# Cross-attention and FFN on eight cores: the FFN's first three tiles batch by batch, LN2 of batch 0 ahead of Wo of batch 1

## Chip, cores and metric

The kernel runs on the 8 cores of one Trainium2 chip. Every core has two of the 16 sequences and a copy of the weights, and no core speaks to another. The metric is the device time in microseconds (us) of the slowest core.

## What is computed

Cut from the reference. `x` is 16 x 100 x 512, the context 16 x 361 x 512, 16 query heads over 4 key heads of 32, hidden width 2048.

```python
def ternary_quant(w_fp32, g=64):
    w = w_fp32.astype(jnp.bfloat16)
    w_g = w.reshape(-1, g)
    scale = jnp.clip(jnp.mean(jnp.abs(w_g), axis=-1, keepdims=True), 1e-08, None)
    q = jnp.clip(jnp.round(w_g / scale), -1, 1)
    w_hat = (q * scale).reshape(w.shape)
    return w + jax.lax.stop_gradient(w_hat - w)
...
x = x + xattn(_layernorm(x), ctx, ctx, mask, Wq, Wk, Wv, Wo)     # softmax(QK/sqrt(dh) + alibi, mask) V Wo
z = _layernorm(x)                                                # "LN2" in this text
gate, up = jnp.split(z @ ternary_quant(w_gate_up).T, 2, axis=-1)
h = jax.nn.silu(gate) * up
x = x + rms_norm(h) @ ternary_quant(w_proj).T
```

## The kernel before

Everything is written out by hand, engine by engine, with semaphores; there is no scheduler. The order in each engine's program is the order in which it runs.

Two streams of work are woven together. One is attention, LN2 and the FFN. The other makes the ternary weights: the FFN weights are 24 units of 128x1024, and each unit goes through a chain over all engines. ScalarE takes 2|w| (`size_to`, L343). TensorE sums it over groups of 64 with a block matrix (`quant_to` on PE, L747, two products of 512 columns into the two banks of `ps_scale`). ScalarE copies the sums out as the scale (L352). VectorE then works in steps, six to a unit and five of them with an instruction: `guard` (L496), `above` (L504), `keep` (L511), `signed` (L475) and `less` (L483). GpSimd issues a DMA that adds the result to the weight in place (`add`, L272); for the last two units VectorE adds instead (`ready`, L489). `ps_scale` holds one unit, so the next unit's sums wait for the scale copy of the one before. Six units are in flight (`RING`), and `above` of a unit waits for the DMA of the unit six before it.

Tables of numbers say how far each engine's part of this chain has to be at each named point of the other stream: `DVE_AT` and `DVE_FFN` in steps, `SIZE_AT`/`SCALE_AT` (and `_FFN`) in units on ScalarE, `PE_AT`, `PE_ROWS`, `PE_COLS`, `PE_PV` and `PE_FFN` in units on TensorE, `FETCH_AT`/`FETCH_WITH` for the raw weight loads on GpSimd's DMA queue, `RSTD_WITH` and `SQUARES_WITH` for what GpSimd does between two `add`s.

The other stream, by its stages on TensorE (B = 2 batches):

- products of Wq, Wk and Wv (L754, `keys`, `values`).
- "row" stage: `select_to` builds the operands of a head group (L816), ScalarE copies them out (L379, L381), `rows` makes the scores of two heads (L841, 16 of them), VectorE takes their maxima (`maxima`, L618). After half a batch `turn_maxima` (L849) turns them, `split_maxima` (L624 to L628) splits them, and a DMA puts them back. In the same loop `cols` (L865) makes transposed scores, ScalarE takes exp (L387), `attend` (L879) multiplies by V.
- `turn_sums` (L888), `reciprocals` (L634), `spread` (L897), `attended` (L640): the division by the sums, batch by batch.
- `project(b)`: the product with Wo (L754, from `wo_s`, 8 records), then on VectorE `residual` (L645), `statistics`, `aggregate`, on GpSimd `rstd_of` (L287, L290), on VectorE `z_of` (L542).
- `turn(k)` (L760) turns the normalised rows; ScalarE's `z_high` (L396) and VectorE's `z_low` (L649) split them into two fp16 parts in `z2T` (part of `ctx_s`).
- the FFN: `gate_up(m)` is one of 16 tiles (32 matmuls in the trace are two tiles; 16 are one), each matmul with 128 columns of weights against 200 tokens, from `z2T`. ScalarE takes silu (L439), VectorE `hidden` (L705), ScalarE `high` and `square` (L444, L449), VectorE `low` (L711), and `down(j)` (L1003) multiplies by the second weights. `gate_up(m)` writes one of three PSUM banks, so tile m waits for `hidden(m - 3)`.

In the kernel before, both `turn`s of LN2 stand behind both projects, and the first tile waits for both batches:

```python
            for b in range(B):
                turn(B + b, 7 - b)
            quant_to(PE_AT["zt"])
            ...
                if m == 0:
                    pe.wait_ge(zl_done, B)
```

Of the kernel before, what the change touches and what calls it, by code (L numbers as in the profile page):

```python
# [52 lines left out]
SUMS_OUT = 17  # L53

# [18 lines left out]
SCALE_AT = {"z0": 0, "z1": 2, "q": 2, "k0": 3, "v0": 3, "k1": 5, "v1": 5, "s2": 5, "s3": 6, "s4": 6, "s5": 6, "s6": 7,
            "s7": 9, "cols": 9, "e3": 11, "e7": 11, "e11": 12, "e15": 13, "e19": 13, "pv0": 13, "pv1": 17, "zh": 17}
SIZE_FFN = [20, 21, 21, 22, 22, 23, 24, 24, 24, 24, 24, 24, 24, 24, 24, 24]
SCALE_FFN = [17, 17, 17, 18, 19, 20, 20, 21, 22, 22, 23, 24, 24, 24, 24, 24]
PE_AT = {"z0": 0, "z1": 1, "qa": 1, "q": 1, "k0": 2, "v0": 2, "k1": 4, "v1": 5, "cols": 7, "sums0": 10, "a0": 11,
         "a1": 11, "s0": 11, "a2": 11, "sums1": 13, "w0": 14, "s1": 15, "w1": 17, "zt": 17}
PE_ROWS = [6, 6, 6, 6, 6, 7, 8, 8, 8, 8]
PE_COLS = [9, 9, 9, 10, 11, 12, 12, 12, 12, 12, 11, 11]  # L80
PE_PV = [4, 13, 13]
PE_FFN = [16, 18, 18, 18, 18, 19, 20, 21, 22, 22, 23, 24, 24, 24, 24, 24]
FETCH_AT = {"start": 0, "z": 2, "wq": 2, "wk": 2, "c0": 0, "wv": 6, "c1": 7}
FETCH_WITH = [8, 12, 12, 12, 12, 12, 12, 12, 12, 12, 12, 12, 12, 12, 12, 12, 12, 12, 12, 12, 12, 12]
# [12 lines left out]
def xattn_ffn(nc, x, ctxT, mask, wq, wk, wv, wo, w_all, qaux, kaux, kcol, out):  # L97
    with ExitStack() as ctx:
# [229 lines left out]
        def _(act):  # L328
# [102 lines left out]
            for b in range(B):  # L431
                z_high(b)
# [31 lines left out]
        def _(dve):  # L464
# [223 lines left out]
            quant_to(DVE_AT["x0"])  # L688
            residual(1)
# [44 lines left out]
        def _(pe):  # L734
# [345 lines left out]
```

## Time and profile before

| | |
|---|---|
| time, median of 3 runs (lowest to highest) | 147.4 us (146.62 to 147.47) |
| the profiled execution: its own time / span of its slowest core | 147.62 / 145.9 us |
| PE busy in the span | 115.3 us (79%) |
| DVE | 110.5 us (76%) |
| ACT | 84.7 us (58%) |
| POOL | 40.2 us (28%) |
| chain that ended last | PE 57%, ACT 16%, DVE 13%, DMA 6% |

All times in the trace are in us from the start of the span of core 6, the slowest core, unless another core is named. The page cuts the span into 40 slices of 3.65 us. The line PEclk gives the TensorE clock that was granted, in tenths of full speed. A busy PE is not PE at its peak: at half clock the same product is busy twice as long. Matmul ends are modelled, so what a stream of them costs is read from the start of one group to the start of the next.

### The profile page before, as it was taken

How to read it: one execution, taken by the hardware profiler on the slowest of the kernel's cores; microseconds unless marked ns; L12 is line 12 of the kernel's file. 1: busy time of each engine (PE TensorE's matmuls, PEld its weight loads, DVE VectorE, ACT ScalarE, POOL GpSimd, SP SyncE). 2: the span in 40 equal slices, each digit the busy share in tenths (PEclk: the TensorE clock that was granted, in tenths of full speed). 3: DMA queues.
4: the chain of work that ended last, by engine and by line, in shares of the span. 5: the costliest groups of instructions: out<-in, count | busy, mean ns of one | idle time of the engine just before them, and what ended most of it. 6: DMA issues, size and time to landing. Idle time of an engine off the chain costs nothing.

```text
span 145.9 us, 2187 instructions; the slowest of 8 cores (142.3 to 145.9 us)
## 1 busy us (share of the span) xinstructions
PE 115.3 (79%) x774; PEld 74.5 (51%) x774; DVE 110.5 (76%) x215; ACT 84.7 (58%) x139; POOL 40.2 (28%) x61
## 2 busy tenths in 40 slices
PE   0079999786965439869989879469978899999980
PEld 0139969384533114322225333158968488778740
DVE  0534088499999499859939999776699999999640
ACT  3070508596699934589682892583798855624200
POOL 4460086603302002002222223402010775342020
PEclk9999999888899985699999999955999999999999
DMA  3999999999999999940660560404003499995003
GB/s 108 267 307 235 227 191 179 233 244 144 167 187 209 193 139 184 204 81 5 109 107 8 94 118 1 72 4 72 0 0 56 79 175 184 179 153 103 0 0 112
DMA packets 8887, 18.71 MB, mean 128 GB/s; under 512 B 972, under 2 KB 1810, under 8 KB 8620
## 3 DMA queue, kind: packets, MB, share of 16 engines
q0 software_dynamic: 7168, 13.03, 54.2%
q1 hardware_dynamic: 1708, 5.55, 12.6%
q8 instruction: 6, 0.10, 0.3%
q14 instruction: 5, 0.04, 0.1%
HBM read 17.14 MB, written 0.41 MB: 120 GB/s over the span
## 4 chain that ended last, share of the span: by engine, by line
PE 57%; ACT 16%; DVE 13%; DMA 6%; issue 4%; SPq 1%; POOL 1%; ACTq 0%; DVEq 0%
PE ps L754 29%; PE ps L1003 8%; ACT qa L343 6%; DMA wq_s<-in_wq 6%; PE ps L747 6%; ACT qs L352 5%; PE ps L879 4%; PE ps L865 3%; PE ps L841 3%; PE ps L816 2%; DVE mx L618 2%; DVE qd L475 2%; DVE qd L504 2%; DVE qd L511 2%; DVE qd L483 1%
## 5 line engine op out<-in xcount | busy, mean ns | idle before, releaser
L272 POOL DMA_DIRECT2D w_ffn<-qd x22 | 20.2, 1022 | 59.8 <-DVE qd L483 59.8
L352 ACT ACTIVATE qs<-ps 128x1024 bf16<-128x1024 f32 x24 | 24.5, 1022 | 17.1 <-PE ps L747 16.8
L343 ACT ACTIVATE qa<-w_ffn 128x1024 bf16<-128x1024 bf16 x23 | 23.2, 1057 | 5.7 <-DMA w_ffn<-in_w_all 5.7
L754 PE MATMUL ps<-ctx_s,w_ffn 128*128 128x200 f16 x256 | 25.3, 262 | 1.3 <-DVE ctx_s L649 1.3
L754 PEld LDWEIGHTS ps<-ctx_s,w_ffn 128*128 128x128 bf16 x256 | 23.7, 103 | 3.5 <-issue 1.6
L747 PE MATMUL ps<-qa,block 128*128 128x512 bf16 x48 | 16.1, 419 | 8.0 <-ACT qs L352 8.0
L496 DVE TENSOR_SCALAR qs<-qs 128x1024 bf16<-128x1024 bf16 x24 | 10.2, 424 | 9.8 <-ACT qs L352 9.8
L504 DVE TENSOR_TENSOR qd<-qa,qs 128x1024 bf16<-128x1024 bf16 x24 | 16.5, 688 | 0.1
L475 DVE SCALAR_TENSOR_TENSOR qd<-w_ffn,qd 128x512 uint32<-128x512 uint32 x24 | 16.5, 689 | 0.0
L483 DVE TENSOR_TENSOR qd<-qd,w_ffn 128x1024 bf16<-128x1024 bf16 x24 | 16.5, 689 | 0.0
L511 DVE TENSOR_TENSOR qd<-qd,qs 128x1024 bf16<-128x1024 bf16 x24 | 16.5, 687 | 0.1
L618 DVE TENSOR_REDUCE mx<-ps 100x2 f32<-100x722 f32 x16 | 14.0, 905 | 1.9 <-PE ps L841 1.8
L1003 PE MATMUL ps<-w_ffn,big 128*100 128x512 bf16 x64 | 14.8, 379 | 0.0
L387 ACT ACTIVATE big<-ps 128x400 f32<-128x400 f32 (+1 forms) x24 | 10.9, 506 | 3.1 <-PE ps L865 2.9
L747 PEld LDWEIGHTS ps<-qa,block 128*128 128x128 bf16 x48 | 4.3, 104 | 14.7 <-issue 13.7
L310 POOL DMA_DIRECT2D ctx_s<-ctx_s x6 | 5.2, 869 | 19.9 <-ACT ctx_s L449 18.3
L261 POOL DMA_DIRECT2D w_ffn<-in_w_all x11 | 8.2, 866 | 8.9 <-DMA wv_s<-in_wv 8.6
L841 PE MATMUL ps<-kst,qst 101*100 101x361 f16 x32 | 9.2, 382 | 1.8 <-DVE mx L618 1.0
L1003 PEld LDWEIGHTS ps<-w_ffn,big 128*100 128x100 bf16 x64 | 7.8, 125 | 5.1
L760 PE MATMUL ps<-ident,zrow 100*128 100x100 f32 x16 | 3.3, 355 | 7.8 <-DVE zrow L542 7.7
L439 ACT ACTIVATE ctx_s<-ps 128x200 f32<-128x200 f32 x16 | 5.1, 335 | 7.4 <-PE ps L754 7.4
L879 PE MATMUL ps<-big,v_s 128*32 128x400 f32 (+1 forms) x48 | 9.4, 505 | 0.0
(84 smaller groups left out, 170.7 us busy)
## 6 DMA issues: line engine op xcount, KB each, us to landing
w_ffn<-in_w_all POOLq DMA_DIRECT2D x11, 512.0 KB, 22.0
w_ffn<-qd POOLq DMA_DIRECT2D x22, 256.0 KB, 4.8
ctx_s<-in_ctxT SPq DMA_DIRECT2D x2, 722.0 KB, 13.5
ctx_s<-ctx_s POOLq DMA_DIRECT2D x6, 200.0 KB, 3.4
wq_s<-in_wq SPq DMA_DIRECT2D x1, 1024.0 KB, 8.7
wo_s<-in_wo SPq DMA_DIRECT2D x1, 1024.0 KB, 10.3
big<-in_w_all SPq DMA_DIRECT2D x1, 512.0 KB, 5.8
xs<-in_x SPq DMA_DIRECT2D x2, 200.0 KB
```

The lines of the kernel that those rows point to most:

```text
L272: pool.dma_start(w_ffn[:, u, :], qd[:, u % RING, :], accum_op=ALU.add).then_inc(w_acc[u % RING], 16)
L343: A(qa[:, u % RING, :], w_ffn[:, u, :], ACT.Abs, scale=2.0).then_inc(abs_done, 1)
L352: A(qs[:, u % RING, :], ps_scale, ACT.Copy).then_inc(scale_done, 1)
L475: V.scalar_tensor_tensor(out=d, in0=w_ffn[:, u, :].bitcast(U32), scalar=SIGNS, in1=d, op0=ALU.bitwise_and, op1=ALU.bitwise_or).then_inc(si ...
L483: V.tensor_tensor(d, d, w_ffn[:, u, :], ALU.subtract).then_inc(less_done, 1)
L504: V.tensor_tensor(qd[:, u % RING, :], qa[:, u % RING, :], qs[:, u % RING, :], ALU.is_gt).then_inc(above_done, 1)
L511: V.tensor_tensor(qd[:, u % RING, :], qd[:, u % RING, :], qs[:, u % RING, :], ALU.mult).then_inc(kept_done, 1)
L618: V.tensor_reduce(mx[0:SQ, b, 2 * n:2 * n + 2], ps[0:SQ, bank:bank + 2, 0:SK], AX.X, ALU.max, negate=True).then_inc(max_done, 1)
L747: last = nc.tensor.matmul(ps[:, e, :], block64[:, :], qa[:, u % RING, e * 512:(e + 1) * 512], start=True, stop=True)
L754: last = nc.tensor.matmul(dst, left, right, start=(i == 0), stop=(i == len(pairs) - 1))
L879: last = nc.tensor.matmul(ps[at_g:at_g + DH, bank, 0:QW], v_s[0:n, b, t, g * DH:(g + 1) * DH] if left is None else left, probs[0:n, b, t, ...
L1003: last = nc.tensor.matmul(ps[0:SQ, 6 + b, :], h[:, 2 * j + mm, b * SQ:(b + 1) * SQ], w_ffn[:, proj_unit(j), mm * D:(mm + 1) * D], start=(j ...
```

## The change

Three things are changed.

1. `project(1)` no longer stands ahead of LN2 of batch 0. VectorE does `z_of` and `z_low` of batch 0 ahead of `residual(1)`, ScalarE does `z_high(0)` on its own, and TensorE turns batch 0 between `spread(1)` and `project(1)`.
2. The first three tiles of the FFN are multiplied batch by batch (`gate_up_of`): three tiles for the 100 tokens of batch 0, then the turn of batch 1, then the same three tiles with the same weights for batch 1. Their matmuls have 100 columns in place of 200, and there are 96 in place of 48.
3. All tables of units and steps have new values, from the start of the kernel on.

The core of the diff (of the tables a line or two):

```diff
+FIRST = 3
...
-DVE_AT = {"z1": 0, "mask": 2, "rowk": 5, "q": 13, "k0": 19, "k1": 28, "r0": 28, "r1": 35, "r2": 38, "r3": 38, "r4":
-          40, "m0": 40, "r5": 40, "r6": 40, "r7": 40, "m1": 58, "rs0": 68, "o0": 77, "rs1": 77, "o1": 77, "x0": 86,
-          "x1": 86, "z": 86, "zl": 93}
+DVE_AT = {"z1": 0, "mask": 3, "rowk": 18, "q": 19, "k0": 21, "k1": 25, "r0": 30, "r1": 33, "r2": 34, "r3": 36, "r4":
+          38, "m0": 38, "r5": 38, "r6": 38, "r7": 38, "m1": 64, "rs0": 76, "o0": 77, "rs1": 81, "o1": 81, "x0": 81,
+          "za": 88, "zb": 90, "x1": 92, "z": 95, "zl": 99}
...
-RSTD_WITH = (13, 13)
+RSTD_WITH = (9, 12)
...
-            for b in range(B):
-                z_high(b)
+            z_high(0)
+            units("za")
+            z_high(1)
             units("zh")
...
             quant_to(DVE_AT["x0"])
+            z_of(B)
+            quant_to(DVE_AT["za"])
+            z_low(0)
+            quant_to(DVE_AT["zb"])
             residual(1)
             statistics(B + 1)
             aggregate(B + 1)
             quant_to(DVE_AT["x1"])
-            for b in range(B):
-                z_of(B + b)
+            z_of(B + 1)
             quant_to(DVE_AT["z"])
-            for b in range(B):
-                z_low(b)
+            z_low(1)
...
             quant_to(PE_AT["s1"])
+            turn(B, 7)
+            quant_to(PE_AT["za"])
             project(1)
             quant_to(PE_AT["w1"])
-            for b in range(B):
-                turn(B + b, 7 - b)
-            quant_to(PE_AT["zt"])
...
-                if m == 0:
+                if m == FIRST:
                     pe.wait_ge(zl_done, B)
...
+            def gate_up_of(m, b):
+
+                if b == 0:
+                    weights(gate_unit(m))
+                pe.wait_ge(zl_done, b + 1)
+                for e in range(2):
+                    last = product(ps[:, 2 + m % 3, e * TOK + b * SQ:e * TOK + (b + 1) * SQ],
+                                   [(w_ffn[:, gate_unit(m), k * 256 + e * P:k * 256 + (e + 1) * P],
+                                     z2T[:, h, k, b * SQ:(b + 1) * SQ]) for k in range(KC) for h in range(2)])
+                if b:
+                    last.then_inc(gu_ps, 1)
...
+            for m in range(FIRST):
+                gate_up_of(m, 0)
+            turn(B + 1, 6)
+            quant_to(PE_AT["zt"])
+            for m in range(FIRST):
+                gate_up_of(m, 1)
             for j in range(PAIRS):
                 quant_to(PE_FFN[2 * j])
-                gate_up(2 * j)
-                gate_up(2 * j + 1)
+                for m in (2 * j, 2 * j + 1):
+                    if m >= FIRST:
+                        gate_up(m)
```

TensorE from the sums of batch 1 to the first tiles of the FFN, before. `rsum` is `spread(1)`, `wo_s,oT` is `project`, `zrow` is `turn`, `qa,block` are unit sums, and `ctx_s,w_ffn` are gate-up tiles, 16 matmuls to a tile:

```order
L897 MATMUL ps<-ident,rsum 32x100 x16
L747 MATMUL ps<-qa,block 128x512 x2
L754 MATMUL ps<-wo_s,oT 100x512 x4
L747 MATMUL ps<-qa,block 128x512 x4
L760 MATMUL ps<-ident,zrow 128x100 x8
L754 MATMUL ps<-ctx_s,w_ffn 128x200 x32
L747 MATMUL ps<-qa,block 128x512 x2
L754 MATMUL ps<-ctx_s,w_ffn 128x200 x64
L747 MATMUL ps<-qa,block 128x512 x4
```

The same place in the changed kernel, with the FFN up to its fourth pair:

```order
L903 MATMUL ps<-ident,rsum 32x100 x16
L753 MATMUL ps<-qa,block 128x512 x2
L766 MATMUL ps<-ident,zrow 128x100 x4
L760 MATMUL ps<-wo_s,oT 100x512 x4
L753 MATMUL ps<-qa,block 128x512 x2
L760 MATMUL ps<-ctx_s,w_ffn 128x100 x48
L766 MATMUL ps<-ident,zrow 128x100 x4
L753 MATMUL ps<-qa,block 128x512 x2
L760 MATMUL ps<-ctx_s,w_ffn 128x100 x48
L760 MATMUL ps<-ctx_s,w_ffn 128x200 x16
L753 MATMUL ps<-qa,block 128x512 x2
L760 MATMUL ps<-ctx_s,w_ffn 128x200 x32
```

The turn of batch 0 has moved ahead of `project(1)`, and the first 48 matmuls of the FFN ahead of the turn of batch 1.

ScalarE at the end of the row stage, before (`qst` and `kst` are the copies of the selected heads, `qa` are 2|w|, `qs` scales):

```order
L381 ACTIVATE kst<-ps 96x361
L343 ACTIVATE qa<-w_ffn 128x1024 x4
L352 ACTIVATE qs<-ps 128x1024
L379 ACTIVATE qst<-ps 96x400
L381 ACTIVATE kst<-ps 96x361
L343 ACTIVATE qa<-w_ffn 128x1024
L352 ACTIVATE qs<-ps 128x1024 x2
```

and in the changed kernel:

```order
L384 ACTIVATE kst<-ps 96x361
L346 ACTIVATE qa<-w_ffn 128x1024
L355 ACTIVATE qs<-ps 128x1024
L382 ACTIVATE qst<-ps 96x400
L384 ACTIVATE kst<-ps 96x361
L346 ACTIVATE qa<-w_ffn 128x1024 x3
L355 ACTIVATE qs<-ps 128x1024 x2
```

The scale that stood behind four 2|w| (unit 6) now stands behind one.

VectorE in the row stage, before, from the second half of batch 0 (`mx` are `maxima`, `mc` and `mrow` are `split_maxima`; `qs<-qs` is `guard`, and the `qd` from `w_ffn` as uint32 is `signed`):

```order
L618 TENSOR_REDUCE mx<-ps 100x2 x2
L624 COPY mc<-ps 8x100
L626 CAST mrow<-mc 8x100
L628 TENSOR_TENSOR mrow<-mc,mrow 8x100
L496 TENSOR_SCALAR qs<-qs 128x1024
L475 SCALAR_TENSOR_TENSOR qd<-w_ffn,qd 128x512
L618 TENSOR_REDUCE mx<-ps 100x2 x4
```

and in the changed kernel:

```order
L622 TENSOR_REDUCE mx<-ps 100x2 x2
L628 COPY mc<-ps 8x100
L630 CAST mrow<-mc 8x100
L632 TENSOR_TENSOR mrow<-mc,mrow 8x100
L487 TENSOR_TENSOR qd<-qd,w_ffn 128x1024
L622 TENSOR_REDUCE mx<-ps 100x2 x2
L515 TENSOR_TENSOR qd<-qd,qs 128x1024
L622 TENSOR_REDUCE mx<-ps 100x2 x2
```

`guard` and `signed` of the next units have gone behind these four maxima, and a `less` and a `keep` of earlier units stand among them.

## Rows read from the trace of the kernel before

**Rows 1.** Spans and mean granted clock, by core.

```profile
core 4: 142.3 us, clock 0.941
...
core 6: 145.9 us, clock 0.934
```

**Rows 2.** Chain that ended last, in order of time: start, us, what.

```profile
91.51 0.70 DVE xs L645
...
94.30 0.56 DVE zrow L542
94.90 0.94 PE ps L760 x4
...
97.12 5.12 PE ps L754 x32
...
138.23 3.51 PE ps L1003 x16
```

**Rows 3.** Timeline of TensorE, up to 65: start, duration, instruction, [wait before].

```profile
29.60 0.69 PE L747 MATMUL ps<-qa,block 128*128 128x512 bf16 x2 [1.21 <-ACT qs L352]
...
36.76 0.55 PE L841 MATMUL ps<-kst,qst 101*100 101x361 f16 x2
...
64.02 0.25 PE L849 MATMUL ps<-ident,mx 100*8 100x100 f32 x1
```

**Rows 4.** Timeline of VectorE in the row stage.

```profile
38.58 2.56 DVE L618 TENSOR_REDUCE mx<-ps 100x2 f32<-100x722 f32 x3
...
49.93 0.43 DVE L496 TENSOR_SCALAR qs<-qs 128x1024 bf16<-128x1024 bf16 x1 [1.87 <-ACT qs L352]
...
54.14 0.24 DVE L624 COPY mc<-ps 8x100 f32<-8x100 f32 x1
...
65.00 0.67 DVE L511 TENSOR_TENSOR qd<-qd,qs 128x1024 bf16<-128x1024 bf16 x1
65.61 0.41 DVE L496 TENSOR_SCALAR qs<-qs 128x1024 bf16<-128x1024 bf16 x1
...
68.35 0.41 DVE L496 TENSOR_SCALAR qs<-qs 128x1024 bf16<-128x1024 bf16 x1
```

**Rows 5.** Timeline of ScalarE, ahead of that wait.

```profile
45.10 3.89 ACT L343 ACTIVATE qa<-w_ffn 128x1024 bf16<-128x1024 bf16 x4
```

**Rows 6.** Windows: stretch, length, busy time and count of each engine, granted clock, DMA.

```profile
87.90:91.40 3.50, 3.50 (x10) 1.33 (x9) 3.32 (x6) 1.02 (x1) 1.26 (x3) 1.00 0.01 2
...
54.50:60.50 6.00, 5.97 (x18) 2.61 (x19) 5.47 (x10) 2.83 (x5) 0.84 (x1) 0.50 1.08 186
```

**Rows 7.** Timeline of VectorE, the division by the sums of batch 0.

```profile
75.58 0.26 DVE L634 RECIPROCAL rsum<-ps 100x16 f32<-100x16 f32 x1 [2.27 <-PE ps L888]
...
79.97 0.57 DVE L640 TENSOR_TENSOR oT<-oT,ps 128x400 f32<-128x400 f32 x1
```

**Rows 8.** Timeline of TensorE, from `project` into the FFN.

```profile
81.80 3.60 PE L754 MATMUL ps<-wo_s,oT 128*100 128x512 f32 x8
85.23 0.59 PE L747 MATMUL ps<-qa,block 128*128 128x512 bf16 x2
...
87.88 3.60 PE L754 MATMUL ps<-wo_s,oT 128*100 128x512 f32 x8
...
102.51 5.66 PE L754 MATMUL ps<-ctx_s,w_ffn 128*128 128x200 f16 x64
108.00 0.59 PE L747 MATMUL ps<-qa,block 128*128 128x512 bf16 x2
109.80 0.59 PE L747 MATMUL ps<-qa,block 128*128 128x512 bf16 x2 [1.21 <-ACT qs L352]
...
115.83 0.59 PE L747 MATMUL ps<-qa,block 128*128 128x512 bf16 x2 [0.53 <-ACT qs L352]
```

**Rows 9.** Timeline of TensorE on core 4, the first two tiles.

```profile
95.83 2.91 PE L754 MATMUL ps<-ctx_s,w_ffn 128*128 128x200 f16 x32 [1.29 <-DVE ctx_s L649]
```

**Rows 10.** DMA issues: queue, count, KB each, median us to landing.

```profile
w_ffn<-qd POOLq DMA_DIRECT2D x22, 256.0 KB, 4.8
```

More of the change, by code:

```diff
@@ L64 @@
 SEL_AT = {"q": (0, 5), "k": (2, 4)}
-DVE_AT = {"z1": 0, "mask": 2, "rowk": 5, "q": 13, "k0": 19, "k1": 28, "r0": 28, "r1": 35, "r2": 38, "r3": 38, "r4":
-          40, "m0": 40, "r5": 40, "r6": 40, "r7": 40, "m1": 58, "rs0": 68, "o0": 77, "rs1": 77, "o1": 77, "x0": 86,
-          "x1": 86, "z": 86, "zl": 93}
-DVE_FFN = [92, 95, 97, 105, 108, 112, 114, 121, 122, 130, 132, 140, 140, 146, 149, 150]
-SIZE_AT = {"z0": 1, "z1": 2, "q": 4, "k0": 4, "v0": 4, "k1": 6, "v1": 6, "s2": 6, "s3": 7, "s4": 7, "s5": 7, "s6": 11,
-           "s7": 12, "cols": 12, "e3": 12, "e7": 12, "e11": 13, "e15": 13, "e19": 13, "pv0": 13, "pv1": 18, "zh": 18}
@@ L73 @@
[L73 to L84, printed above, removed]
-RSTD_WITH = (13, 13)
-SQUARES_WITH = [4, 14, 14, 16, 19, 21, 22]
+DVE_AT = {"z1": 0, "mask": 3, "rowk": 18, "q": 19, "k0": 21, "k1": 25, "r0": 30, "r1": 33, "r2": 34, "r3": 36, "r4":
+          38, "m0": 38, "r5": 38, "r6": 38, "r7": 38, "m1": 64, "rs0": 76, "o0": 77, "rs1": 81, "o1": 81, "x0": 81,
+          "za": 88, "zb": 90, "x1": 92, "z": 95, "zl": 99}
@@ new lines @@
+DVE_FFN = [83, 103, 103, 111, 111, 117, 119, 129, 126, 136, 137, 143, 147, 150, 150, 150]
+SIZE_AT = {"z0": 1, "z1": 2, "q": 2, "k0": 4, "v0": 5, "k1": 6, "v1": 6, "s2": 7, "s3": 7, "s4": 8, "s5": 8, "s6": 9,
+           "s7": 12, "cols": 12, "e3": 12, "e7": 12, "e11": 14, "e15": 14, "e19": 14, "pv0": 15, "pv1": 16, "za": 21,
+           "zh": 21}
+SCALE_AT = {"z0": 0, "z1": 2, "q": 2, "k0": 3, "v0": 3, "k1": 4, "v1": 5, "s2": 5, "s3": 6, "s4": 6, "s5": 6, "s6": 7,
+            "s7": 7, "cols": 9, "e3": 11, "e7": 11, "e11": 12, "e15": 13, "e19": 13, "pv0": 13, "pv1": 16, "za": 17,
+            "zh": 18}
@@ new lines @@
+SIZE_FFN = [21, 21, 21, 21, 22, 22, 22, 24, 24, 24, 24, 24, 24, 24, 24, 24]
+SCALE_FFN = [18, 18, 18, 19, 20, 21, 21, 21, 22, 24, 24, 24, 24, 24, 24, 24]
+PE_AT = {"z0": 0, "z1": 0, "qa": 1, "q": 2, "k0": 2, "v0": 3, "k1": 4, "v1": 5, "cols": 8, "sums0": 7, "a0": 14, "a1":
+         14, "s0": 13, "a2": 14, "sums1": 14, "w0": 15, "s1": 16, "za": 16, "w1": 17, "zt": 18}
+PE_ROWS = [6, 6, 7, 7, 7, 7, 7, 7, 8, 9]
+PE_COLS = [9, 9, 9, 10, 11, 12, 12, 12, 12, 12, 12, 12]
+PE_PV = [3, 13, 13]
+PE_FFN = [12, 13, 15, 18, 19, 20, 21, 21, 22, 24, 24, 24, 24, 24, 24, 24]
@@ L89, in gate_unit @@
+FETCH_AT = {"start": 0, "z": 2, "wq": 4, "wk": 0, "c0": 0, "wv": 3, "c1": 11}
+FETCH_WITH = [11, 12, 12, 12, 12, 12, 12, 12, 12, 12, 12, 12, 12, 12, 12, 12, 12, 12, 12, 12, 12, 12]
+RSTD_WITH = (9, 12)
+SQUARES_WITH = [4, 15, 17, 18, 20, 21, 22]
 def gate_unit(m):
```

## The prediction

> **What bounds it now.** I read the cores first: core 6 is the slowest [rows 1], and all times below are its own. Next the chain in order of time. From 97.12 to the end it stays almost wholly on TensorE: gate-up tiles, `down` products, the last 16 of them at 138.23 [rows 2]. So the FFN stage is bound by TensorE, and the end moves with the moment at which the first tiles are done and with the waits behind them. Ahead of 97.12 it is a relay. TensorE waits in the row stage and in LN2, and VectorE sets the pace in most of 38 to 80. The timelines show two things there. VectorE stood 1.87 us for a scale at 49.93 [rows 4], because ScalarE had put four 2|w| from 45.10 on, 3.89 us, ahead of that scale [rows 5]. And LN2 of batch 1, which began at 91.51, is followed by TensorE at half clock: the two first tiles take 5.12 us [rows 2], where core 4 took 2.91 [rows 9].
>
> **The change, part by part.** The sum runs along the chain, with the place before in brackets.
>
> *Row stage.* One unit sum now follows each of the key and value products. Before, two stood together and the second waited 1.21 us [rows 3]. That brings the first score product (before 36.76 [rows 3]) to about 35.4. Before, VectorE took its first maximum at 38.58 [rows 4], after 28 unit steps; now 25 stand ahead, done at about 35.5, so it can start when the product is there, at 35.85. Until the copy that lets the third score product of batch 1 go, VectorE now does ten maxima at 0.83 (2.56 us for three, less the overlap [rows 4]), a split (0.7), a copy (0.17), one `guard` (0.34) and eight other steps (0.60, as from 65.00 to 65.61 [rows 4]): 14.3 us, plus 0.75 of waiting for the second product. That is 50.9 (before 54.3, the copy at 54.14 [rows 4]). The 1.87 us wait is gone, as that scale stands behind one 2|w| and is there at 45.1, while its `guard` comes at 51.4. From here to the turn of the last maxima it was 9.7 us, to 64.02 [rows 3], with TensorE at half clock (0.50 from 54.5 to 60.5 [rows 6]). The order of products is the same but for one unit sum, so I take 9.5, still at half clock, since TensorE is as idle ahead of it as it was: 60.4. VectorE then returns to unit steps at 61.3 (65.00 [rows 4]): 3.7 us early, with two steps less behind it.
>
> *To the first `project`.* A unit takes VectorE 2.74 us (65.61 to 68.35 [rows 4]), a step 0.457. Before, 18 steps stood ahead of the reciprocals of batch 0, and VectorE then waited 2.27 us, until 75.58 [rows 7]; 10 more led to `attended(0)` at 79.97 [rows 7]. Now it is 26 and 12: 38 x 0.457 = 17.4, with 0.65 for the two operations, 79.35. TensorE has turned the sums of batch 1 at about 78.9, so `project(0)` starts at 79.5 (81.80 [rows 8]): 2.3 us early. The wait of 2.27 has been filled with steps, and 0.6 of it comes back as a wait of TensorE.
>
> *LN2 of batch 0 ahead.* A `project` takes 3.43 us (81.80 to 85.23 [rows 8]), so its result is there at 82.95. From `residual` to the end of `z_of` it is 3.35 us (91.51 to 94.86 [rows 2]); 0.1 is added because `attended(1)` stands between: 86.4. A turn at full clock is half of the 0.94 in rows 2. `project(1)`, which waits behind it, starts at 86.9 (87.88 [rows 8]) and ends at 90.35. So the move gives back 1.3 of the 2.3 us: TensorE has nothing to do from about 84.9 to 86.4. With the unit sum behind it (0.43) the first tile may go at 90.8. `z_low(0)` must be done by then: seven steps behind `z_of` (3.3 us) and 0.55, 90.3. It is hidden, with half a microsecond to spare; a longer delay of VectorE would show one for one.
>
> GpSimd takes `rstd` of batch 0 ahead of three `add`s. They are ready at 73 and now wait until 85.8. An `add` lands 4.8 us after its issue [rows 10], so the first is there at 90.7, and the step that needs its ring place comes at about 94. That costs nothing while this cover of 3 us lasts. The raw loads stand in the same DMA queue in the same order, two of them issued earlier behind a load still running: nothing.
>
> *Three tiles in halves.* 48 matmuls of 200 columns become two times 48 of 100. At full clock 64 of the old took 102.51 to 108.00 [rows 8], 86 ns each. The new one costs at least half of that, 43 ns, and at most 86, since the same weights were loaded beside each old one in that time. I take 65, the middle, as no row shows which of the two ends binds: 3.1 us a half. The first half runs 90.8 to 93.9. Beside it VectorE does a step, `residual(1)`, the statistics, two steps and `z_of`, until 94.25; turn until 94.75, `z_high` until 95.3; three steps end at 96.05, `z_low(1)` at 96.6. The second half starts at 96.75 and ends at 99.85. Before, tile 2 ended at 102.51 + 16 x 0.086 = 103.9. So 4.05 us early, of which some 2.2 are the half clock that the first two tiles had (core 4 shows 2.91 for 5.12 [rows 9]).
>
> The Trainium skill ("TensorE: Matmul & The Clock Gate", Back-to-back issue gap) speaks against halving: it states that a stream of weight loads and matmuls at 128 columns sustains about 81 ns each, so that fewer columns don't shorten it in proportion. By it a half would take about 3.9 us (an estimate from that figure) and the time would be 0.8 to 1.2 us longer than my sum: 0.8 for the second half, up to 0.4 where the first half delays the turn. Rows 8 allow it, and no run here has such a stream yet.
>
> *The rest of the FFN* does the same work in the same order: 13 tiles, 8 `down`s, the sums of squares, 6 unit sums. Before, it had two waits, 1.21 and 0.53 us [rows 8]. The 1.21 stands where two unit sums follow each other. The new order has two such places, so 2 x 1.21: 0.7 us given back. VectorE doesn't bind: it enters the FFN nine steps further (95 for 86).
>
> Sum: 147.62 (this execution) - 4.05 + 0.7 = 144.3. That execution lies 0.2 above the median of 147.4, so the sum stands for the median too: **144.3**.
>
> **Rivals.**
> - *More gain.* Row stage at full clock (products and sums at half of what they took: 1.5 us less up to 60.4), or the short matmuls near 43 ns (1 us less). For it: 0.50 lasted some 6 us only [rows 6]. Against: TensorE is no busier ahead of it than it was. About 142.5.
> - *Half clock in the second half.* TensorE works only a turn and a unit sum between 93.9 and 96.75, and before it fell to half clock in LN2 after just such waits [rows 2]. At half clock a short matmul takes up to 130 ns, so 3.1 us more: 147.4, no change.
> - *VectorE sets the end.* More steps ahead of the reciprocals and of `z_low(0)`. If the row stage brings only 1 us instead of 3.7, VectorE is at 64.0 there, `attended(0)` at 82.0, `project(0)` 0.2 us later than before, and only the clock of the first tiles is won: 147.62 - 1.5 + 0.7 = 146.8.
> - *Slower: the clock falls before `project(1)`.* The turn put ahead of it makes TensorE wait from 84.9 to 86.4. Before, it kept 1.00 over this product [rows 6] with 0.8 us of waiting ahead. At half clock the product takes 6.9 us in place of 3.43, the first half 6.2. `residual(1)` starts at 93.9, `z_low(1)` ends at 100, and the second half runs from 100.1 to 103.2 at full clock, to 106.3 at half. With the 0.7: 147.6 to 150.7, middle 149.2. It decides as soon as the first 48 short matmuls start after 94.
>
> **How the numbers follow.** 0.57 for the forecast, 0.14 for more gain, 0.12 for the half clock in the second half, 0.08 for VectorE, 0.09 for slower. The range leaves out the upper third of the last case, the far end of the first and some of the errors of a sum with this many links: 141.8 to 147.3. Alone, the likeliest case has 143.2 to 145.5. Within 1%, which is about what a measurement of this kernel can tell from no change, is 145.9 to 148.9. Faster by more: the forecast but for 0.05 of it, and the gain, 0.66, with 0.06 of the clock and VectorE cases: 0.72. Same: 0.19. Slower: 0.09.
>
> **What would show it.** In the profile after: the wait of VectorE for a scale at 49.93 gone, and the last turn of maxima near 60.4 rather than 64.0; `project(0)` at 79.5, `project(1)` at 86.9; two groups of 48 short matmuls of about 3.1 us each, starting at 90.8 and 96.75; the third tile done at 99.85; two waits of 1.2 us for scales in the FFN. The forecast is wrong if the row stage ends later than 62, if either group takes over 4.1 us, or if the granted clock is at 0.5 between 87 and 100.

## The result: 3 per cent slower on this chip, by a lower TensorE clock in the FFN

The changed kernel takes 151.78 us (median of 4, 151.08 to 152.19) where the kernel before takes 147.44 (146.62 to 147.95) on the same chip, chip A below. The ratio is 1.031 [1.023, 1.040] (in brackets, here and below, a 95% interval). The forecast was 144.3, with a range to 147.3: wrong, and on the wrong side. Ratios here and below leave out executions marked slow, in which one die (cores 0 to 3, or 4 to 7) is over 1% longer at a lower clock or the time is over 1.5% above the fastest, but of the four here two are marked and two are not, though all four have pairs of cores at a lower clock, so this ratio sets throttled executions against the kernel before.

The first view is again that of the cores: span and mean granted clock of each, changed kernel.

```profile
core 0: 140.0 us, clock 0.963
core 1: 142.4 us, clock 0.969
core 2: 149.2 us, clock 0.866
core 3: 149.8 us, clock 0.894
core 4: 150.1 us, clock 0.874
core 5: 150.0 us, clock 0.885
core 6: 141.3 us, clock 0.952
core 7: 143.1 us, clock 0.966
```

Four cores, two neighbouring pairs, are 6 to 10 us longer than the others and have a lower clock. The forecast of 144.3 meant a span of 142.6 (the kernel before has 145.9 for 147.62 [rows 1]); the other four cores have 140.0 to 143.1. The page of core 4, the slowest, shows it as well: the line of the granted clock in 40 slices of 3.75 us, in tenths.

```profile
span 150.1 us, 2285 instructions; the slowest of 8 cores (140.0 to 150.1 us)
...
PE 121.6 (81%) x822; PEld 78.1 (52%) x822; DVE 110.9 (74%) x215; ACT 85.9 (57%) x139; POOL 40.1 (27%) x61
...
PEclk9999999999995557999999998668888888888888
```

PE is busy for 121.6 us, 6.3 more than before, and from the 25th slice on (90.1 us) no digit is above 8. The windows of core 4 say when it fell. Columns: stretch, length, busy time and count of PE, PEld, DVE, ACT, POOL, then the granted clock, DMA share, GB/s.

```profile
89.40:91.60 2.20, 2.20 (x31) 1.49 (x30) 2.17 (x5) 2.20 (x3) 0.00 (x0) 0.98 0.91 156
91.60:95.20 3.60, 2.44 (x31) 1.69 (x28) 3.10 (x8) 1.77 (x3) 2.87 (x4) 0.81 0.15 28
...
97.00:99.00 2.00, 2.00 (x28) 2.00 (x26) 1.16 (x3) 0.89 (x2) 0.00 (x0) 0.50 1.08 186
...
103.00:138.00 35.00, 32.59 (x237) 25.55 (x235) 28.16 (x56) 18.14 (x35) 11.43 (x13) 0.81 0.53 89
```

The clock is 1.00 when the first group of 48 short matmuls (100 columns each) starts, falls to 0.81 in that group, and stays there to the end, but for a stretch near 0.50 ahead of 99. The timeline of core 4 shows the start of the first group, and the second with tile 3 (start, duration, instruction, [wait before]):

```profile
90.40 2.48 PE L760 MATMUL ps<-ctx_s,w_ffn 128*128 128x100 f16 x48
...
96.32 5.37 PE L760 MATMUL ps<-ctx_s,w_ffn 128*128 128x100 f16 x64 [1.13 <-DVE ctx_s L653]
```

The same view of core 6, which kept its clock, answers to [rows 3] and [rows 8]:

```profile
33.84 0.47 PE L847 MATMUL ps<-kst,qst 101*100 101x361 f16 x2
...
58.12 0.25 PE L855 MATMUL ps<-ident,mx 100*8 100x100 f32 x1
...
78.25 3.60 PE L760 MATMUL ps<-wo_s,oT 128*100 128x512 f32 x8
...
85.08 0.56 PE L766 MATMUL ps<-ident,zrow 100*128 100x100 f32 x4 [1.01 <-DVE zrow L546]
85.48 3.60 PE L760 MATMUL ps<-wo_s,oT 128*100 128x512 f32 x8
88.91 0.59 PE L753 MATMUL ps<-qa,block 128*128 128x512 bf16 x2
89.34 2.28 PE L760 MATMUL ps<-ctx_s,w_ffn 128*128 128x100 f16 x48
92.98 0.56 PE L766 MATMUL ps<-ident,zrow 100*128 100x100 f32 x4 [1.35 <-DVE zrow L546]
...
95.27 4.93 PE L760 MATMUL ps<-ctx_s,w_ffn 128*128 128x100 f16 x64 [1.29 <-DVE ctx_s L653]
...
105.01 0.59 PE L753 MATMUL ps<-qa,block 128*128 128x512 bf16 x2 [1.21 <-ACT qs L355]
...
114.89 0.59 PE L753 MATMUL ps<-qa,block 128*128 128x512 bf16 x2 [1.21 <-ACT qs L355]
```

From the start of the first group to the end, cores 0 and 1 took 50.7 and 50.8 us (140.0 - 89.3, 142.4 - 91.6), cores 2 and 3, which fell, 58.4 (149.2 - 90.8, 149.8 - 91.4). So the fall costs 7.7 us a core, and the kernel 150.1 - 143.1 = 7.0 us over its slowest core that kept its clock. Without it the time would be about 144.8, an estimate. All four recorded executions on chip A have such pairs, not always the same: cores (2,3) with (4,5), (2,3) with (6,7), (0,1), (2,3). For the first, the profiled one, the windows show it; for the other three it is read from spans of 148.3 to 150.5 us at mean clocks of 0.87 to 0.90.

On VectorE of core 6, the 1.87 us wait of [rows 4] for a scale is gone, as forecast: the `guard` follows at once.

```profile
50.14 0.25 DVE L632 TENSOR_TENSOR mrow<-mc,mrow 8x100 f16<-8x100 f32 x1
50.32 0.41 DVE L500 TENSOR_SCALAR qs<-qs 128x1024 bf16<-128x1024 bf16 x1
```

So two questions: what makes the pairs fall, and is the rest of the forecast right?

### The profile page after: what moved, and what is told of

Read it like the earlier page. It is cut to its first block, busy times and chain, and to the rows that moved or that the text cites. A ratio compares the mean times of both kernels' runs of the same rounds, so it can differ in the third digit from the quotient of the medians.

```text
span 150.1 us, 2285 instructions; the slowest of 8 cores (140.0 to 150.1 us)
## 1 busy us (share of the span) xinstructions
PE 121.6 (81%) x822; PEld 78.1 (52%) x822; DVE 110.9 (74%) x215; ACT 85.9 (57%) x139; POOL 40.1 (27%) x61
## 4 chain that ended last, share of the span: by engine, by line
PE 53%; DVE 17%; DMA 13%; ACT 9%; issue 3%; POOL 2%; SPq 1%; ACTq 0%; POOLq 0%
PE ps L760 26%; PE ps L1020 11%; DMA w_ffn<-in_w_all 7%; PE ps L753 6%; ACT qs L355 5%; DMA qst<-mrow 4%; PE ps L885 3%; DVE mx L622 3%; DVE qd L508 3%; DMA xs<-in_x 2%; DVE qd L487 2%; DVE qd L515 2%; PE ps L871 2%; POOL rstd L293 2%; DVE qd L479 2%
## 5 line engine op out<-in xcount | busy, mean ns | idle before, releaser
L275 POOL DMA_DIRECT2D w_ffn<-qd x22 | 20.7, 1036 | 36.7 <-DVE qd L487 36.7
L760 PE MATMUL ps<-ctx_s,w_ffn 128*128 128x200 f16 (+1 forms) x304 | 28.6, 266 | 1.1 <-DVE ctx_s L653 1.1
L760 PEld LDWEIGHTS ps<-ctx_s,w_ffn 128*128 128x128 bf16 x304 | 27.3, 112 | 3.7 <-DVE ctx_s L653 1.7
L753 PE MATMUL ps<-qa,block 128*128 128x512 bf16 x48 | 16.7, 436 | 6.2 <-ACT qs L355 6.2
L1020 PE MATMUL ps<-w_ffn,big 128*100 128x512 bf16 x64 | 17.9, 437 | 0.0
L500 DVE TENSOR_SCALAR qs<-qs 128x1024 bf16<-128x1024 bf16 x24 | 10.2, 425 | 7.9 <-ACT qs L355 7.9
L1020 PEld LDWEIGHTS ps<-w_ffn,big 128*100 128x100 bf16 x64 | 8.9, 143 | 6.5 <-issue 0.2
L313 POOL DMA_DIRECT2D ctx_s<-ctx_s x6 | 5.1, 843 | 25.5 <-ACT ctx_s L453 25.5
L847 PE MATMUL ps<-kst,qst 101*100 101x361 f16 x32 | 10.3, 422 | 1.1 <-DVE mx L622 0.9
L711 DVE SCALAR_TENSOR_TENSOR big<-ps,ctx_s 128x200 f32<-128x200 f32 x16 | 5.6, 362 | 7.5 <-ACT ctx_s L443 7.4
## 6 DMA issues: line engine op xcount, KB each, us to landing
wo_s<-in_wo SPq DMA_DIRECT2D x1, 1024.0 KB, 10.2
```

Source lines behind the costliest of these rows:

```text
L275: pool.dma_start(w_ffn[:, u, :], qd[:, u % RING, :], accum_op=ALU.add).then_inc(w_acc[u % RING], 16)
L753: last = nc.tensor.matmul(ps[:, e, :], block64[:, :], qa[:, u % RING, e * 512:(e + 1) * 512], start=True, stop=True)
L760: last = nc.tensor.matmul(dst, left, right, start=(i == 0), stop=(i == len(pairs) - 1))
L1020: last = nc.tensor.matmul(ps[0:SQ, 6 + b, :], h[:, 2 * j + mm, b * SQ:(b + 1) * SQ], w_ffn[:, proj_unit(j), mm * D:(mm + 1) * D], start=(j ...
```

## Experiments

The kernels ran later on five chips, B to F. The chip of the runs above has no number on record, so that A is a sixth chip, and not one of the five in another condition, is taken and not shown. Each kernel is compared with the kernel before on its own chip, so ratios are compared across chips, and times within one. "No 0.81" is read from the windows of the profiled execution, and for the others from the mean clocks and spans of their cores.

### Chip B: without the group, with the group alone

Theory A: the group of short matmuls pulls the clock down. Rival: the new tables do. `e1_whole` and `e4_first1` keep tables and move, and split no tile or one:

```diff
-FIRST = 3
+FIRST = 0     # e1_whole; e4_first1 has 1
```

> The changed kernel with FIRST = 0: new order of LN2, new unit tables, but the first three tiles whole (200 columns, 48 matmuls) and after both batches' LN2. In the changed kernel the granted clock falls to 0.81 on two pairs of neighbouring cores (2 and 3, 4 and 5), about 0.6 us after both cores of the pair are within their first 48 short matmuls, and stays there to the end. Theory A (the short matmuls, each with a new weight load every 47 ns, run by both cores of a pair at once, bring the clock down): no core at 0.81 in the FFN, spans of 141 to 145 us, time 143.5 to 146.5 us, faster than before by 1 to 2.5%. Theory B (the earlier and denser FFN stage that the new tables and the new order give brings it down, whatever the form of the first tiles): pairs of cores still at 0.81 from about 97 us on, time 150 to 153 us.

> The changed kernel with FIRST = 1: one tile in halves (two groups of 16 short matmuls, 0.76 us each), the other two whole. Theory A: a group of 0.76 us is hardly longer than the 0.6 us after which the clock fell, and two cores of a pair are rarely that close; at most one pair at 0.81 in some executions, mostly none: spans 141 to 144, time 143 to 146 us, up to 150 when a pair falls. Theory B: 150 to 152 us.

Measured: 147.98 us, 1.013 [1.008, 1.018], and 147.38, 1.012 [1.005, 1.018]. No core at 0.81.

`e2_burst_old` is the kernel before with a group of 48 short matmuls behind `project(1)`, on ternary data, its result unused:

```diff
+            for m in range(4):
+                weights(m)
+            for m in range(3):
+                for e in range(2):
+                    product(ps[:, 2, e * TOK:e * TOK + SQ],
+                            [(w_ffn[:, m, k * 256 + e * P:k * 256 + (e + 1) * P],
+                              w_ffn[:, 3, (2 * k + h) * P:(2 * k + h) * P + SQ]) for k in range(KC) for h in range(2)])
```

> The kernel before, with its own tables and order, plus 48 short matmuls (100 columns, ternary weights against ternary data, into a free PSUM bank, read by nobody) right behind the product with Wo of batch 1. Nothing of the computation is left out. In itself the addition is 2.3 us of TensorE on the way to LN2, of which up to 2 come back because the first tiles no longer start at half clock. Theory A: wherever the two cores of a pair reach this group within about 2 us of each other, both fall to 0.81 for the rest of the FFN; some 8 us on those cores, time 152 to 156 us. Theory B: no core at 0.81 in the FFN, time 147 to 150 us.

Measured: 148.11, 1.016 [1.010, 1.021]. No 0.81.

`e3_zero` is the changed kernel, with zeros for the tokens of the first group:

```diff
-                                     z2T[:, h, k, b * SQ:(b + 1) * SQ]) for k in range(KC) for h in range(2)])
+                                     z2T[:, h, k, b * SQ:(b + 1) * SQ] if b else zeros[:, :])
+                                    for k in range(KC) for h in range(2)])
```

> The changed kernel, but the first 48 short matmuls (batch 0, three tiles) have a tile of zeros as moving operand, so for batch 0 the first three tiles of the hidden layer are left out; the second 48 are as they were. Same instructions, same weight loads, same times. If the fall comes from the electrical load of the data that moves (theory A, in that form), no core falls at 91 to 92 us; the second group may then do it at about 97, or not at all, in which case spans are 140 to 143 us and the time about 143 to 145. If it comes from the rate of instructions or from the weight loads alone, pairs fall at 91 to 92 as before and the time is 150 to 152. Theory B also says 150 to 152.

Measured: 144.57, 0.988 [0.984, 0.992]. No 0.81. With one chip alone this looked like theory A in the form "real data pull the clock down", but the changed kernel itself had not run on chip B.

### Chip C: the changed kernel again

`after_again` is the changed kernel, unchanged.

> The changed kernel once more, unaltered, beside the variants. Theory A (the first 48 short matmuls, run by both cores of a pair at once, bring the pair's clock to 0.81): pairs at 0.81 from about 92 us, in the profile those whose two cores start the first group less than 2 us apart (before: 0.2 and 0.6 us apart on the two pairs that fell, 2.1 and 2.3 us on the two that did not); spans 148 to 151 on these and 139 to 143 on the others; time 150 to 152. If the fall belonged to the chip and not to the kernel: no pair at 0.81, time about 144.

Measured: 144.26, 0.988 [0.981, 0.995]. No pair fell. The first groups on the pairs of cores started 1.7, 0.6, 1.5 and 0.8 us apart; on chip A those that fell were 0.6 and 0.2 apart, those that did not 2.3 and 2.1. Each core's times count from the start of its own span, and how these starts lie to each other no row tells, so a close start is neither shown nor ruled out as a condition. Theory A in its plain form, that the group is enough, falls here: the same group ran and no pair fell.

`e5_burst_dense` is `e2_burst_old` with the queries as data, `e6_paced` lets the second and third tile of the first group wait for steps of LN2, `e7_wo_zero` gives `project(1)` zeros for its attention:

```diff
# e6_paced, in gate_up_of
+                if b == 0 and m:
+                    pe.wait_ge((x1_done, aggr_done)[m - 1], (B, 2 * B)[m - 1])
```

> The kernel before with the same 48 added short matmuls behind the product with Wo of batch 1 as in the experiment with ternary data, but their moving operand is the fp16 query data, which has few zeros. Nothing is left out of the computation. With ternary data no core fell, though three pairs ran the group 1.0 us apart. Theory A with the data in it (short matmuls on dense data): pairs at 0.81 in the FFN of the old kernel too, time 152 to 155 us. Theory B (it takes the earlier and denser stage of the new tables): no core at 0.81, time 147.5 to 149 us as with ternary data.

> The changed kernel, but the first group is spread: the second of its three tiles waits for the residual of batch 1, the third for the statistics of batch 1. That work lies in the 1.35 us in which TensorE waited for the turn anyway, so the spread should cost at most 0.3 us. Theory A: 16 short matmuls at a time (0.76 us) with pauses, as in the experiment with one tile in halves, where none fell: no pair at 0.81, spans 139 to 143, time 143.5 to 145.5, faster than before by 1 to 2%. If the pauses let the clock drop to half instead, the second group and the first whole tiles take up to 2.5 us more: 145 to 147.5. Theory B: 150 to 152.

> The changed kernel, but the product with Wo of batch 1 has zeros as weights, so attention is left out of batch 1's rows; instructions and times are unchanged, and the first group of short matmuls works on real data. Theory A1 (the group alone is enough): pairs fall to 0.81 as before, time 150 to 152. Theory A2 (it takes the fp32 product with Wo and the group behind it, 5.7 us without a pause): no core falls, time 143 to 145.

Measured: 147.52, 1.010 [1.005, 1.016]; 144.88, 0.987 [0.983, 0.991]; 145.94, 0.994 [0.988, 1.000]. As the changed kernel beside them didn't fall, they don't tell what pulls the clock. `e7_wo_zero` lies between the two bands expected for it: in its profile four cores have stretches near 0.50 in the second group, which with tile 3 takes 4.90 to 6.51 us there and 3.67 on the others; why they are more than in `after_again`, where one core has it (4.91), is open. `e6_paced` does tell that the first group has slack: its waits cost nothing that shows.

### Chip D: four times the load

`e8_long` issues the first group four times. `e9_long_zero` does so with zeros in three of the four. `e10_long_wide` puts 80 matmuls of 200 columns ahead of the group.

```diff
-            for m in range(FIRST):
-                gate_up_of(m, 0)
+            for r in range(4):                   # e8_long
+                for m in range(FIRST):
+                    gate_up_of(m, 0)
```

> The first group of 48 short matmuls is issued four times over, on the same data: 192 short matmuls, at the 47 ns that one took at the granted clock 1.00 some 9.1 us in place of 2.28, of which the wait for the turn behind it (1.35 us on core 0 of the changed kernel) hides a part: 5.5 us or so more than the changed kernel. Theory A, short matmuls that follow each other at 47 ns by themselves bring a pair of cores to the granted clock 0.81: here there are four times as many, so pairs fall to 0.81 on this chip too, in most executions, and the time is 144.3 + 5.5 + about 7 = 157 us. Theory B, the state of the chip decides, and the group no more than gives the occasion: nothing falls on a chip where the changed kernel runs at 1.00, and the time is about 150 us.

> As the kernel with 192 short matmuls, but the moving operand of the first three repeats is zeros (the last repeat is the real one). Theory A in the form that the switching of the data draws the current: no pair at 0.81, about 150 us, while the kernel with real data falls. Theory A in the form that the rate of instructions and of weights alone decides: the same 0.81 and the same time as with real data. Theory B: about 150 us in both.

> In place of the three repeats, 80 matmuls of 200 columns on the queries as loaded (five tiles of 16, at 86 to 91 ns each by the rows of whole tiles, 6.9 to 7.3 us) stand ahead of the first group: about the same added time with about half as many loads of weights. Theory A in the form that the loads of weights draw the current: no 0.81 here, about 150 us, but 0.81 in the kernel with 192 short ones. Theory A in the form that TensorE's being full decides: 0.81 in both. Theory B: about 150 us in both.

Measured: 149.29, 1.021 [1.013, 1.028]; 149.55, 1.024 [1.018, 1.030]; 148.91, 1.020 [1.014, 1.027]. Core 0 of the first and of the third, timeline:

```profile
89.35 8.64 PE L760 MATMUL ps<-ctx_s,w_ffn 128*128 128x100 f16 x192
...
99.56 2.29 PE L760 MATMUL ps<-ctx_s,w_ffn 128*128 128x100 f16 x48 [0.77 <-DVE ctx_s L653]
```

```profile
89.94 7.03 PE L760 MATMUL ps<-qstage,w_ffn 128*128 128x200 f16 x80
```

192 short matmuls in a row run at 45 ns each and no core goes to 0.81: on this chip four times the load doesn't do what the group did on chip A.

### Chip D and chip E: the two waits for scales

`v1_spread_sums` moves two places of the tables, so that no two unit sums follow each other in the FFN.

```diff
-SCALE_FFN = [18, 18, 18, 19, 20, 21, 21, 21, 22, 24, 24, 24, 24, 24, 24, 24]
+SCALE_FFN = [18, 18, 18, 19, 19, 20, 20, 21, 22, 23, 24, 24, 24, 24, 24, 24]
...
-PE_FFN = [12, 13, 15, 18, 19, 20, 21, 21, 22, 24, 24, 24, 24, 24, 24, 24]
+PE_FFN = [12, 13, 15, 18, 19, 20, 20, 21, 22, 23, 24, 24, 24, 24, 24, 24]
```

> The changed kernel with two places of its unit tables moved, so that no two unit sums stand behind each other in an FFN slot (PE_FFN 20, 20, 21, 22, 23, 24 and SCALE_FFN 18, 19, 19, 20, 20, 21, 22, 23, 24 in the middle). The two waits of 1.21 us for scales, at 103.74 and 113.62 us on core 0 of the changed kernel, should go. If they are on the path that sets the end, as the prediction took it with 0.7 us for both, the time is 0.7 to 2.4 us below the changed kernel's, 142 to 143.6 us on a chip where its FFN runs at 1.00; if VectorE sets the end of the FFN, it is the same, 144.3.

> The changed kernel with the unit sums spread (no two in a slot), beside the changed kernel on the same chip. With the two waits of 1.21 us on the path: 0.7 to 2.4 us below the changed kernel. With VectorE setting the end: the same within 0.5 us. The run on the chip before this gave 0.985 of the kernel before, where the changed kernel on another chip had 0.988, so 0.5 us less is the likeliest here.

Measured: 144.90, 0.985 [0.976, 0.995] on chip D; 144.29, 0.987 [0.981, 0.992] on chip E, where the changed kernel (`after_third`, below) has 144.56, 0.987. No gain that can be told. Core 0 on chip E shows why:

```profile
104.46 1.53 PE L760 MATMUL ps<-ctx_s,w_ffn 128*128 128x200 f16 x16 [0.65 <-DVE big L711]
...
109.32 0.59 PE L753 MATMUL ps<-qa,block 128*128 128x512 bf16 x2 [1.16 <-ACT qs L355]
```

Two waits of 1.21 became one of 1.16 for a scale and one of 0.65 for `hidden`.

### Chip E: the changed kernel, and without the split, side by side

> The changed kernel as it is, once more. If the fall to 0.81 comes with the kernel on every chip now and then: some of its executions have a pair at 0.81 and 150 us or more. If only the first chip does it: 0.985 to 0.99 of the kernel before, about 144.3 us, no pair at 0.81.

> The changed kernel with whole first tiles (none multiplied batch by batch). If this chip makes the changed kernel fall to 0.81 and the group of short matmuls is why: 1.01 of the kernel before as on the other chip, 148 us, no 0.81, while the changed kernel has 150 or more. If only the chip is why: 0.81 here too, 154 us. If nothing falls: 148 us beside 144.3, so the split is worth 3.7 us of PE's work in place of waiting and of half clock.

> The changed kernel whose first group multiplies zeros (batch 0's share of the first three tiles is left out of the result). If the changed kernel falls to 0.81 here: with zeros no fall and about 144.5 us if the data's switching is why, the same fall and 150 us or more if the instructions are. If nothing falls: 144.5 us in both.

Measured: 144.56, 0.987 [0.982, 0.992]; whole tiles 147.91, 1.011 [1.006, 1.016]; zeros 145.02, 0.988 [0.982, 0.994]. Nothing fell. Zeros in place of data change nothing that can be told. On one chip, the split is worth 3.35 us (147.91 - 144.56). What it saves stands in the timeline of core 0 of `e1_again`:

```profile
92.83 0.56 PE L766 MATMUL ps<-ident,zrow 100*128 100x100 f32 x4 [3.46 <-DVE zrow L546]
...
95.21 6.96 PE L760 MATMUL ps<-ctx_s,w_ffn 128*128 128x200 f16 x64 [1.39 <-DVE ctx_s L653]
```

TensorE waits 3.46 us for the turn, and its first four tiles take 6.96 us, where 64 such matmuls at full clock took 5.5 [rows 8]. With the split the wait is filled by the first group and 1.35 us of it are left.

### Chip F: once more, and the split under the old tables

`e11_split_alone` has the move and the split, and all tables of the kernel before. The new names take their neighbours' values:

```diff
+          "za": 86, "zb": 86, "x1": 86, "z": 86, "zl": 93}
...
+            "s7": 9, "cols": 9, "e3": 11, "e7": 11, "e11": 12, "e15": 13, "e19": 13, "pv0": 13, "pv1": 17, "za": 17, "zh": 17}
...
+          "a1": 11, "s0": 11, "a2": 11, "sums1": 13, "w0": 14, "s1": 15, "za": 16, "w1": 17, "zt": 17}
```

> The changed kernel as it is, on one more chip. If the fall to 0.81 belongs to the kernel: a pair at 0.81 from the first group of short matmuls on in some executions, 150 us or more. If it belongs to the first chip: about 0.987 of the kernel before, 144.4 us.

> The move of LN2 of batch 0 and the split of the first three tiles, with all tables of units as in the kernel before (the new names take the values of their neighbours: 86 for VectorE, 18 and 17 for ScalarE, 16 for TensorE). If the move and the split carry the gain by themselves: project(0) as before at about 81.8, project(1) about 89.1, first group about 92.6, second about 97.6, third tile done about 100 us against 101.5 to 103.9 before: 1.5 to 3 us less, 0.98 to 0.99 of the kernel before. If the gain needs the 2.3 us that the new tables win ahead of project(0): 0.995 or more.

Measured: the changed kernel 144.75, 0.989 [0.985, 0.993], no pair down in 12 executions. `e11_split_alone` 154.03, 1.053 [1.048, 1.058]: a miss by 9 us. ScalarE, then TensorE, then VectorE of its core 3:

```profile
98.54 1.02 ACT L353 ACTIVATE qs<-ps 128x1024 bf16<-128x1024 f32 x1 [4.64 <-PE ps L751]
99.46 0.50 ACT L397 ACTIVATE ctx_s<-ps 128x400 f16<-128x400 f32 x1
```

```profile
91.06 0.93 PE L764 MATMUL ps<-ident,zrow 100*128 100x100 f32 x4 [4.51 <-DVE zrow L544]
...
92.63 5.43 PE L758 MATMUL ps<-wo_s,oT 128*100 128x512 f32 x8
97.90 0.59 PE L751 MATMUL ps<-qa,block 128*128 128x512 bf16 x2
```

```profile
90.46 0.55 DVE L544 TENSOR_SCALAR zrow<-xs,mv,rstd 100x512 f32<-100x512 f32 x1 [0.73 <-POOL rstd L291]
99.99 0.57 DVE L651 SCALAR_TENSOR_TENSOR ctx_s<-ps,ctx_s 128x400 f16<-128x400 f32 x1 [8.98 <-ACT ctx_s L397]
```

My values made queues. On VectorE, the unit steps that the old table puts ahead of `z_of` of batch 0 kept it until 90.46, and TensorE waited 4.51 us for it. On ScalarE, `z_high(0)` stood behind the scale of unit 17, whose sum I had left behind `project(1)` on TensorE. So batch 0 waited for the product that it should go ahead of, VectorE stood 8.98 us, and `project(1)`, after that wait of 4.51, ran partly at half clock and took 5.3 us (92.63 to 97.90) for 3.43. What each of these costs wasn't taken apart. The run says nothing of a split with sound tables; it says that the move needs tables of its own.

## Why the prediction was wrong

**The step that failed** is the last term of the sum, "*The rest of the FFN* does the same work in the same order". The work and the order were the same, the clock was not: four cores did it at 0.81. That term was taken as 0 besides the two waits, and the lower clock, which held from the first group on, made it +7.0 us. No rival had it: both rivals on the clock spoke of 0.50 after a wait, while this fall came while TensorE was busiest. The sign that the FFN might be throttled stood in the profile of before, and I did not read it. In the page of before, core 6, the line of the granted clock has four slices of 8 (25.5 to 40 us), and the windows of core 4 of the kernel before say 0.81:

```profile
PEclk9999999888899985699999999955999999999999
```

```profile
28.00:36.00 8.00, 6.10 (x37) 4.85 (x38) 7.10 (x14) 6.78 (x13) 2.42 (x3) 0.81 1.04 217
```

On chip A, then, both kernels go to 0.81 once: the kernel before in the products of keys and values and the row stage, the changed one in the FFN, while its own clock from 24 to 44 is 1.00 on core 4. On chips B and C two kernels with the same program up to `project(1)` (`e2_burst_old`, `e5_burst_dense`) keep 1.00 in all windows from 24 to 44 on all cores. The Trainium skill ("TensorE: Matmul & The Clock Gate", Seeing it yourself) names a peak-current limit that takes a whole die to 13/16 of the clock, 0.81. The level agrees with these rows, and so does the whole die in the kernel before (cores 0 to 3 at 0.81 from 24 to 28). In the changed kernel two cores of a die of four fell, so there the rows differ. The Trainium skill says in the same place that all-zero operands don't trip it; the runs with zeros can't show that here, as the runs with data did not trip it either.

**What is shown and what is open.** Shown: on chip A the fall begins in the first group, and its 7 us make the result, for in the same execution the cores that kept their clock end where the forecast had them (140.0 to 143.1, forecast 142.6). The same program in 22 executions on chips C, E and F has 0.987 to 0.989 of the kernel before, and no pair falls in the FFN.

Not settled: why it does on chip A. There it goes with the changed kernel: all four of its executions have it, while the four of the kernel before, 146.62 to 147.95 us, leave no room for 7 us. Which of the three changes gives the occasion wasn't tried there. Elsewhere the group alone, real or dense data, and four times the load were not enough. Nor does it take the changed kernel for a pair to go down: on chips C and F three of 36 executions of the kernel before have two neighbouring cores at a mean clock of 0.80, with spans of about 156 us. That chip A granted less under the same work is the likeliest, as its kernel before was throttled too; but chip A wasn't met again as far as is known, the group was never taken away there, and this is argued, not shown.

**The rest, point by point.** The forecast was worked out for core 6, the slowest before. In the changed kernel core 6 is among the earliest, so its rows above flatter the change; the slowest core that kept its clock is core 7:

```profile
35.31 0.47 PE L847 MATMUL ps<-kst,qst 101*100 101x361 f16 x2
...
60.70 0.37 PE L855 MATMUL ps<-ident,mx 100*8 100x100 f32 x1
...
80.28 3.65 PE L760 MATMUL ps<-wo_s,oT 128*100 128x512 f32 x8
...
87.56 3.60 PE L760 MATMUL ps<-wo_s,oT 128*100 128x512 f32 x8
...
91.42 2.28 PE L760 MATMUL ps<-ctx_s,w_ffn 128*128 128x100 f16 x48
...
97.34 3.67 PE L760 MATMUL ps<-ctx_s,w_ffn 128*128 128x100 f16 x64 [1.29 <-DVE ctx_s L653]
```

The last two columns are means of eight cores on chip C, where no core is at 0.81 before these points: `e5_burst_dense` with the old tables and order, and the changed kernel (`after_again`).

| step | before, core 6 | forecast | after, core 7 | old, chip C | changed, chip C |
|---|---|---|---|---|---|
| first score product | 36.76 | 35.4 | 35.31 | 35.5 | 34.1 |
| last turn of maxima | 64.02 | 60.4 | 60.70 | 62.3 | 59.6 |
| project(0) | 81.80 | 79.5 | 80.28 | 80.1 | 79.1 |
| project(1) | 87.88 | 86.9 | 87.56 | 86.2 | 86.4 |
| first group | | 90.8 | 91.42 | | 90.3 |
| second group | | 96.75 | 97.34 | | 96.2 |

- *Row stage.* The moments came as forecast, and most of the reason holds: with no core at 0.81 the new tables bring the last turn 2.7 us forward on chip C, and 3.0 on chip F (62.1 in `e11_split_alone`, which has the old tables up to there, 59.1 in `after_fourth`), where the forecast had 3.6. The rest fits chip A's throttled profile of before, whose cores reach that turn at 63.1 on average. I had put all of it down to unit order.
- *To project(1).* Of these 2.7 to 3.0 us only 1.0 (chip C) to 1.3 (chip F, 79.9 to 78.6) are left at `project(0)`; the forecast had 2.3. At `project(1)` it won 1.0 us, and at equal clocks nothing is left: over the eight cores it starts at 86.1 on average in `e2_burst_old` and 86.2 in `e5_burst_dense`, at 86.4 in `after_again`, 86.6 in `after_third` and 85.9 in `after_fourth`. The move gives back about 1.3, as the prediction said; too little had been won ahead of it.
- *Three tiles in halves.* 48 short matmuls take 2.28 us, 47 ns each, near my lower bound of 43; I took 65. The sustained 81 ns of the Trainium skill ("TensorE: Matmul & The Clock Gate", Back-to-back issue gap), given for 128 columns, would have made 3.9 us, an estimate from that figure; these rows, of 100 columns with a fresh weight load for each matmul, disagree, and the measurement decides. In the first half the difference gains nothing, as TensorE then waits 1.35 us for the turn; `e8_long` shows the same cover from the other side, since 6.36 us of added matmuls (8.64 - 2.28) put the second group off by 4.3 (10.2 us behind the start of the first, against 5.9 on core 0 of chip A). In the second half it is worth 48 x 18 ns, 0.9 us.
- *Half clock in the second half.* The rival had 0.12 and came on some cores: the group with tile 3 takes 3.67 us at full clock (core 0) and 4.93 on core 6; on core 1 of `after_fourth` 6.48, and that core ends at 144.1 where the others end at 140 to 141. Up to 2.8 us, against 3.1 forecast. The prediction's own sign against itself, 0.50 between 87 and 100, thus showed as well, on core 6 and, in the windows above, on core 4.

```profile
96.35 6.48 PE L760 MATMUL ps<-ctx_s,w_ffn 128*128 128x100 f16 x64 [1.30 <-DVE ctx_s L653]
```

- *The two waits for scales* are there, 1.21 each. I gave back 0.7 for them; taking them away brings nothing measurable (`v1_again`), as other waits take their place.
- *Slower: the clock falls before project(1).* It didn't: 3.43 us (85.48 to 88.91 on core 6) after a wait of 1.01. `e11_split_alone` shows the mechanism with a longer wait: half clock after 4.51 us.
- *What the change is worth without the fall:* 1.8 to 2.4 us (146.39 to 144.56, 146.62 to 144.26, 146.62 to 144.75). The forecast had 3.1, the excess being about what the kernel before is longer on chip A (147.4 against medians of 146.1 to 146.6 on the others), where its profile has the stretch at 0.81. That the time itself, 144.3, is met within 0.5 us on chips C, E and F is in part luck, as errors cancel: on core 7 `project(1)` comes 0.7 us later than forecast, and the second group is 0.9 us shorter.

## To carry to other kernels

Read the clock line of the profile of before through all stages, not only in the one that changes: a stretch at 0.81 under load says that the clock can be taken away on this chip, and the sum needs a rival in which that happens in the stage that TensorE bounds. It also says that part of the time ahead is not the program's, so a step must not be credited with it. Compare the slowest core with the slowest core, or means with means: core 6 is last in one kernel and among the first in the other. When a piece of work is moved ahead of another, follow it on every engine's queue: in `e11_split_alone`, 9 us slower than the changed kernel, unit steps and a scale stood in front of it.

## Not expected of the hardware

- Pairs of neighbouring cores fell to 0.81 while the other pair of the die did not (windows of the profiled execution; by mean clocks of 0.87 to 0.90 in the other three), in four of four executions on chip A and in none of 22 on three others. In the kernel before on chip A it was whole dies (24 to 28 us on cores 0 to 3, 28 to 40 on cores 4 to 7).
- Matmuls of 100 columns, each with a new 128x128 weight tile, follow each other every 47 ns (48 in 2.28 us), and 192 in 8.64 us, every 45: half the 86 ns of 200 columns [rows 8].
